# Last stage of a two-layer model: early norms and weight loads, routing in four pieces, the layer gate on a chunk's sum, four activation slots

**Profile.** The page is one execution under the profiler, slowest core; times in us unless marked ns, Lnnn a source line. Parts: engine busy times, 40 slices in busy tenths (PEclk is TensorE's granted clock), DMA queues, the critical chain, the costliest instruction groups (busy, mean ns, idle before and its releaser), DMA issues. The chain is left out here.

```text
span 4723.9 us, 93743 instructions
## 1 busy us (share of the span) xinstructions
PE 4224.1 (89%) x31657; PEld 1769.3 (37%) x31657; DVE 3951.2 (84%) x4470; ACT 3687.0 (78%) x4730; POOL 740.5 (16%) x735
## 2 busy tenths in 40 slices
PE   4899999999999999999999998567999999999988
PEld 2233333333333333333333332353555555555455
DVE  5899999999999999999999999635666666666677
ACT  6899999999999999999999999224444444444466
POOL 1100000000000000000000000223454444444410
PEclk7999999999999999999999999587999999999999
DMA  7311111111111111111111110230000000000000
GB/s 225 106 36 39 31 34 39 35 29 39 37 28 39 39 30 35 39 32 33 39 36 29 39 38 15 82 108 4 3 3 3 2 4 3 3 2 3 16 8 12
DMA packets 82163, 162.65 MB, mean 34 GB/s; under 512 B 18116, under 2 KB 39584, under 8 KB 75332
## 3 DMA queue, kind: packets, MB, share of 16 engines
q1 hardware_dynamic: 79956, 156.38, 14.2%
q0 software_dynamic: 2048, 4.21, 0.3%
HBM read 124.77 MB, written 39.96 MB: 35 GB/s over the span
## 5 line engine op out<-in xcount | busy, mean ns | idle before, releaser
L680 ACT ACTIVATE wave<-ps_steps 128x1024 f32<-128x1024 f32 x2560 | 2489.2, 1461 | 0.9 <-PE ps_steps L636 0.9
L718 DVE SCALAR_TENSOR_TENSOR acc<-wave,acur,acc 128x2048 f32<-128x2048 f32 x1024 | 2410.1, 2354 | 49.5 <-ACT wave L680 13.4
L636 PE MATMUL ps_steps<-mrow,kneg 52*128 52x512 bf16 x5120 | 993.4, 385 | 50.9 <-ACT wave L680 50.9
L636 PE MATMUL ps_steps<-mrow,kst 52*128 52x512 bf16 x5120 | 972.6, 377 | 0.0
L636 PE MATMUL ps_steps<-qst,kneg 52*128 52x512 bf16 x5120 | 972.5, 377 | 0.0
L636 PE MATMUL ps_steps<-qst,kst 52*128 52x512 bf16 x5120 | 972.0, 376 | 0.0
L1555 ACT ACTIVATE pr<-ps_s,nb 128x640 f32<-128x640 f32 (+7 forms) x512 | 375.2, 737 | 547.6 <-DVE nb L1603 546.4
L1579 POOL TENSOR_TENSOR pr<-pr,ri 128x640 f32<-128x640 f32 (+7 forms) x512 | 577.7, 1146 | 664.0 <-DVE ri L1608 663.2
L1603 DVE TENSOR_REDUCE nb<-ps_s 128x1 f32<-128x640 f32 (+7 forms) x512 | 364.2, 753 | 372.8 <-PE ps_s L1438 372.8
L636 PEld LDWEIGHTS ps_steps<-mrow,kneg 52*128 52x128 bf16 x5120 | 245.2, 93 | 1042.4 <-ACT wave L680 1024.5
L668 ACT ACTIVATE wt<-acc 128x2048 f32<-128x2048 f32 x257 | 605.0, 2354 | 3.3 <-DVE acc L718 3.3
(11 more groups left out here) (260 smaller groups left out, 2926.5 us busy)
## 6 DMA issues: line engine op xcount, KB each, us to landing
qst<-qs SPq DMA_DIRECT2D x128, 240.0 KB
qst<-qs SPq DMA_DIRECT2D x128, 160.0 KB
qs<-qp SPq DMA_DIRECT2D x60, 256.0 KB, 3.8
qst<-qs SPq DMA_DIRECT2D x128, 80.0 KB
w<-in_w SPq DMA_DIRECT2D x32, 256.0 KB, 3.1
ks<-kp SPq DMA_DIRECT2D x24, 256.0 KB, 3.6
kst<-ks SPq DMA_DIRECT2D x128, 48.0 KB
kneg<-ks SPq DMA_DIRECT2D x128, 48.0 KB
```

The source lines that it names most:

```text
L636: last = nc.tensor.matmul(ps[:, slot[m], a, :], k, q, start=start, stop=stop, skip_group_check=True)
L680: nc.scalar.activation(wave[:, f, qh, :, :], ps[:, slot[m], :, :], ACT.Sin, scale=TURN).then_inc(sines, 1)
L718: nc.vector.scalar_tensor_tensor(out=total, in0=wave[:, f], scalar=acur[:, w, f:f + 1], in1=total, op0=ALU.mult, op1=ALU.add).then_inc(sum ...
```

**Old kernel.**

| | us |
|---|---|
| median of three executions | 4719.23 (4718.8 to 4728.09) |
| profiled execution: its time / its span | 4725.88 / 4723.9 |
| PE busy over the span | 4224.1 (89%) |
| DVE (VectorE) busy | 3951.2 (84%) |
| ACT (ScalarE) busy | 3687.0 (78%) |
| POOL (GpSimd) busy | 740.5 (16%) |

**Computes.**

```python
h = layernorm(x) * (1 + cb) + sb                # per batch
logits = h @ router_weight                      # 8 experts
w = softmax of the top two logits, scattered to 8 columns
gate, up = (h @ gate_up_proj + bias)            # 8 experts, 128 each
gate = minimum(gate, 7);  up = clip(up, -7, 7)
act  = (up + 1) * gate * sigmoid(1.702 * gate)
down = act @ down_proj + down_proj_bias         # per expert
x = x + gb * sum_e w[:, e] * down[:, e]         # gb per batch and feature
```

**Change tried.** In the attention's drain, the weights of the last stage are loaded once the loop's own loads are done, and chunks 0 and 1 are normed, transposed and modulated. The last stage starts with step 0 at once; batch 0 is scored after step 1 and routed in steps 2 and 3. Later routings are cut into four pieces in four consecutive steps, on TensorE as on VectorE. `up`, `sil`, `upc` and `hid` get four slots; the down matmul comes three steps behind and the sum four. The down weights and biases are used as loaded; a chunk's eight products are summed in an accumulator of its own, the bias is added there, and `finish` multiplies by the layer's gate and adds to `x`. The factor 1/1.702 moves into ScalarE's eviction of `up`.

```diff
+            tail = ((g.tail["wr"][:], g.src["wr1"]), (g.tail["gub"][:], g.src["gub1"]),
+                    (g.tail["dn"][:], g.src["dn1"].rearrange("e i d -> i e d")))
+            for dst, src in tail + tuple((g.tail["gu"][:, e], g.src["gu1"][e]) for e in range(E1)):
+                sp.dma_start(dst, src).then_inc(weights_in, 16)
+            sp.wait_ge(weights_in, 16 * (len(tail) + E1))
...
+            def turn_h(c):
+
+                pe.wait_ge(normed_y, c + 1)
+                for k in range(4):
+                    last = nc.tensor.transpose(ps_s[:, 0, c, P * k:P * (k + 1)], g.tail["hn3"][:, c, k, :], g.ident[:])
+                last.then_inc(turned_h, 1)
...
+                if t >= 6 - g.FIRST:
+                    turn_h(t - (6 - g.FIRST))
...
+            for c in range(g.FIRST):
+                act.wait_ge(veps, c + 1)
+                nc.scalar.activation(g.sd[:, 1, 4 * c:4 * c + 4], g.sd[:, 0, 4 * c:4 * c + 4], ACT.Sqrt).then_inc(root, 1)
+                act.wait_ge(shifted, c + 1)
+                for k in range(4):
+                    t = 4 * c + k
+                    last = nc.scalar.activation(g.tail["hn3"][:, c, k, :], g.x[:, t, :], ACT.Identity, bias=g.sd[:, 3, t:t + 1],
+                                                scale=g.sd[:, 2, t:t + 1])
+                last.then_inc(normed_y, 1)
+            for c in range(g.FIRST):
+                act.wait_ge(turned_h, c + 1)
+                nc.scalar.activation(g.tail["hT1"][:, 0, c, :], ps_s[:, 0, c, :], ACT.Identity, bias=g.mod[:, 1, 3, 0:1],
+                                     scale=g.mod[:, 1, 4, 0:1])
...
+            def eps(c):
+
+                ts = slice(4 * c, 4 * c + 4)
+                v.wait_ge(aggr, 4 * c + 4)
+                nc.vector.tensor_scalar(g.sd[:, 0, ts], g.mv[:, ts, 1], EPS, None, ALU.add).then_inc(veps, 1)
+
+            def turn_over(c):
+
+                ts = slice(4 * c, 4 * c + 4)
+                v.wait_ge(root, c + 1)
+                nc.vector.reciprocal(g.sd[:, 2, ts], g.sd[:, 1, ts]).then_inc(rinv, 1)
+                v.wait_ge(rinv, c + 1)
+                nc.vector.scalar_tensor_tensor(out=g.sd[:, 3, ts], in0=g.mv[:, ts, 0], scalar=-1.0, in1=g.sd[:, 2, ts],
+                                               op0=ALU.mult, op1=ALU.mult).then_inc(shifted, 1)
...
+                if 1 <= t <= g.FIRST:
+                    turn_over(t - 1)
                 if t < g.EARLY:
                     add_y(t)
+                if t < g.FIRST:
+                    eps(t)
...
+    NH = 4
+    LAG = 4
+    DOWN = 3
...
+        N_AT, BIAS_AT = (4, 7), (13, 15)
+        LOGITS_AT, ROUTE_AT, TURN_AT = 8, 12, 6
+        FINISH_AT = (13, 3)
...
-                pe.wait_ge(scaled_db, b + 1)
+                pe.wait_ge(db_in, 16 * TB)
                 side_free(side["bias", c])
-                nc.tensor.matmul(pss[:], wT[:], dbg[:, b % 2, h].rearrange("p t d -> p (t d)"), start=True, stop=True).then_inc(side_mm, 1)
...
-                pe.wait_ge(scaled_dn, c // 2 + 1)
                 for j in range(4):
-                    last = nc.tensor.matmul(psd[:, k % 2, j, :], hid[:, k % 2, P * j:P * (j + 1)], dng[:, c // 2 % 2, e, :],
+                    last = nc.tensor.matmul(psd[:, k % 2, j, :], hid[:, k % NH, P * j:P * (j + 1)], dn[:, e, :],
...
-            turn_h(0)
-            turn_h(1)
-            score(0)
-            for k in range(NK + 2):
+            for k in range(NK + DOWN):
...
+                if k >= DOWN:
+                    down(k - DOWN)
+                if k == 1:
+                    for part in range(4):
+                        score(0, part)
...
-                        if s == LOGITS_AT:
-                            score(b)
+                        if LOGITS_AT <= s < LOGITS_AT + 4:
+                            score(b, s - LOGITS_AT)
...
-            norm(0)
-            norm(1)
-            modulate(0)
-            modulate(1)
             act.wait_ge(cols_set, 3)
-            half_tanh(0)
...
+                if k >= NH:
+                    act.wait_ge(up_cut, k - NH + 1)
+                nc.scalar.activation(up[:, k % NH, :], psu[:, k % 2, :], ACT.Identity, bias=bcol[:, 1, e:e + 1],
+                                     scale=1.0 / GALPHA).then_inc(up_out, 1)
+                if k >= NH:
+                    act.wait_ge(hid_done, k - NH + 1)
                 act.wait_ge(gate_low, k + 1)
-                nc.scalar.activation(sil[:, k % 2, :], low[:, k % 2, :], ACT.Silu, bias=bcol[:, 2, 0:1], scale=-GALPHA).then_inc(silu, 1)
...
+                if k == FIRST_TANH:
+                    half_tanh(0)
...
-            nc.gpsimd.tensor_scalar(gbs[:], g.bc[:, 5], 1.0 / GALPHA, None, ALU.mult).then_inc(gbs_set, 1)
-            pool.wait_ge(gbs_set, 1)
-            pool.wait_ge(dn_in, 16)
-            for b in range(B):
-                if b >= 2:
-                    pool.wait_ge(down_mm, 2 * E1 * (b - 1))
-                nc.gpsimd.tensor_tensor(dng[:, b % 2], dn[:], gbs[:, b:b + 1, :].to_broadcast([P, E1, D]), ALU.mult).then_inc(scaled_dn, 1)
-                if b == 0:
-                    pool.wait_ge(db_in, 16 * TB)
-                if b >= 2:
-                    pool.wait_ge(side_mm, side["bias", 2 * b - 3] + 1)
-                nc.gpsimd.tensor_tensor(dbg[:, b % 2].rearrange("p h t d -> p (h t) d"), db[:].rearrange("p h t d -> p (h t) d"),
-                                        g.bc[0:TB * E1, 5, b:b + 1, :].to_broadcast([TB * E1, TB, D]), ALU.mult).then_inc(scaled_db, 1)
...
+            def route(b, part):
+
+                if part == 0:
+                    v.wait_ge(logits, 4 * (b + 1))
+                    done(nc.vector.tensor_copy(lg[:], psl[:, 0:TB * E1].rearrange("p (t e) -> p t e", e=E1)))
+                    for t in range(TB):
+                        nc.vector.max(top[:, t, :], lg[:, t, :]).then_inc(maxes, 1)
+                    v.wait_ge(maxes, 2 * TB * b + TB)
+                    done(nc.vector.tensor_tensor(col[:, 0, :], top[:, :, 1], top[:, :, 0], ALU.subtract))
+                elif part == 1:
+                    for t in range(TB):
+                        nc.vector.max_index(idx[:, t, :], top[:, t, :], lg[:, t, :]).then_inc(maxes, 1)
+                    v.wait_ge(maxes, 2 * TB * (b + 1))
+                    done(nc.vector.tensor_copy(idf[:], idx[:]))
+                elif part == 2:
+                    for k in range(2):
+                        done(nc.vector.tensor_tensor(hot[:, k], iob, wide(idf[:, :, k]), ALU.is_equal))
+                else:
+                    v.wait_ge(tanhs, b + 1)
+                    done(nc.vector.tensor_scalar(col[:, 2, :], col[:, 1, :], -0.5, 0.5, ALU.mult, ALU.add))
+                    done(nc.vector.tensor_scalar(col[:, 3, :], col[:, 1, :], 0.5, 0.5, ALU.mult, ALU.add))
+                    for k in range(2):
+                        done(nc.vector.tensor_tensor(hot[:, k], hot[:, k], wide(col[:, 2 + k, :]), ALU.mult))
+                    nc.vector.tensor_tensor(wt[:, b], hot[:, 0], hot[:, 1], ALU.add).then_inc(weights, 1)
+                    v.wait_ge(weights, b + 1)
...
+                v.wait_ge(summed, 16 * (c // 2) + BIAS_AT[c % 2] - LAG + 1)
+                ac = acc[:, c % 2].rearrange("p t d -> p (t d)")
+                nc.vector.tensor_tensor(ac, ac, pss[:], ALU.add).then_inc(side_done, 1)
...
+            def finish(c):
+
+                v.wait_ge(summed, E1 * (c + 1))
+                ac, xc = acc[:, c % 2], g.x[:, 4 * c:4 * c + 4, :]
+                nc.vector.tensor_tensor(ac, ac, g.bc[:, 5, c // 2:c // 2 + 1, :].to_broadcast([P, 4, D]), ALU.mult).then_inc(scaled, 1)
+                v.wait_ge(scaled, c + 1)
+                nc.vector.tensor_tensor(xc, xc, ac, ALU.add).then_inc(joined, 1)
...
+                if k >= NH:
+                    v.wait_ge(hid_done, k - NH + 1)
+                nc.vector.tensor_scalar(upc[:, k % NH, :], up[:, k % NH, :], (1.0 - GLIM) / GALPHA, (1.0 + GLIM) / GALPHA,
...
+                    out, part, w = acc[:, c % 2, j, :], psd[:, k % 2, j, :], wt[:, c // 2, 4 * (c % 2) + j, e:e + 1]
+                    if e == 0:
+                        if c >= 2:
+                            v.wait_ge(joined, c - 1)
+                        last = nc.vector.tensor_scalar(out, part, w, None, ALU.mult)
+                    else:
+                        last = nc.vector.scalar_tensor_tensor(out=out, in0=part, scalar=w, in1=out, op0=ALU.mult, op1=ALU.add)
...
+                if k == 2:
+                    for part in range(3):
+                        route(0, part)
+                if k == 3:
+                    route(0, 3)
                 if k >= LAG:
                     total(k - LAG)
+                if s == FINISH_AT[1] and k >= 16:
+                    finish(2 * (k // 16) - 1)
...
-                    if b < B and s == ROUTE_AT:
-                        best_two(b)
-                        weigh(b)
+                    if b < B and ROUTE_AT <= s < ROUTE_AT + 4:
```

(120 more changed lines are left out.)

18 lines of the change are left out of this document (3 added, 15 removed).

**Estimate beforehand.** The last stage was taken as a 64-step pipeline with TensorE nearly full, losing time only at known places. Savings of 14 + 15 + 6 + 4 less 3 gave 36 us, so 4719 - 36 = 4683 us, range 4668 to 4700.

**Effect.** New time over old: 0.9963, so close to no change.

The changed kernel takes 4709.23 us (median of ten executions, 4698.2 to 4715.85), the kernel before 4726.01 us in the ten executions beside them: a ratio of 0.9963, interval 0.9954 to 0.9971. It is faster by 16.8 us, where 36 were forecast, and lies above the stated range.

A forecast was written before the change was run, and what follows sets the result against it.

The forecast's parts named there:

- The start: Opening of the last stage: norms, weights, transposes move ahead, scores behind two gate/up pairs, no first-step wait for routing; 14 us saved.
- Routing: Three later routings: four pieces, a lag of four and four slots stop VectorE's routing draining the pipeline; 5 us each, 15 saved.
- GpSimd: Last stage: two products no longer stretched beside GpSimd's weight scaling; 3 us each with the wait after, 6 us saved.
- deeper slots: Every step of the last stage: deeper slots take out some short waits; 4 us saved.
- Given back: VectorE's new passes (11 us, mostly idle time), last pair behind the last sum 1.4 us, drain norming perhaps 1.5; 3 us lost.
- The way named for the other side: Last stage: VectorE as full as TensorE, its drain wait delays output projection, stalls in every chunk; about 4735 us; slower 0.02.

**Why the prediction was wrong.**

**The size of the gain was wrong, not its sign.** 36 us were forecast and 16.8 us measured (4709.23 against 4726.01 us). The main cause of the gain is the opening of the last stage, 14.5 us. The main cause of the shortfall is that the longer lags left the slack between VectorE's sum and the down matmul that waits for it at one step: with two steps the stage takes 202.0 us instead of 229.4. A stage time is that of one profiled execution, from VectorE's first instruction in the last stage to the end (245.5 us before, 229.4 after). The lead is how much sooner after that first instruction the changed kernel begins ScalarE's eviction of the gate in the same one of the 16 steps of a batch.

**The start: right in size, but not all of it was kept.** 14 us were forecast from norms, transposes and routing leaving the front of the stage. The eviction of the first gate leads by 14.5 us. With the norms of the first two chunks put back into the stage it took 7.7 us more (237.1 against 229.4), so that part is theirs. It includes the clock: over the first 10 us of the stage the granted clock was 0.50 before and 1.00 after, and the first gate pair took 2.06 and 1.10 us. The other 6.8 us come from scores and routing that now run behind the first steps. The first down matmul, forecast 7 to 8 us into the stage, came at 9.4 us with one more gate/up pair ahead of it, and at 7.0 us when the down matmul stood two steps behind as before. The prediction put no price on the routing of the first batch at its new place: it stops TensorE for 2.91 us there, and the lead falls from 15.2 us at step 5 to 11.2 at step 9.

**Routing: the step that failed.** The prediction said that four pieces, a lag of four and four slots would keep VectorE's routing from draining the pipeline, worth 15 us. The old holes did go: up to step 12 the lead grows by 7.4, 8.1 and 8.0 us in the first three batches (from step 9, 1 and 0), 23.5 us together, of which 4.6 are GpSimd's part below. But new holes of the same kind stand right behind them, at steps 13 to 1, and take 5.0, 3.8 and 6.8 us back, 15.6 together. So 3.3 us are left of the 15, and the first routing at its new place costs as much again (4.0 us, above). In the new holes the bias add and the new gate pass (the multiplication by the layer's gate and the addition to `x`) share a step with a routing piece, 3.4 us of VectorE's time beside the step's own work; with the gate pass of even chunks moved away from that step, the stage took 222.6 us. With the whole routing in one block again it took 229.3 us against 229.4: in sum the pieces gave nothing. Where the granted clock was 1.00 in both, in the second batch, the block took 20.2 us from step 12 to step 1 and the pieces 18.3; elsewhere a fall of the clock ate that up.

**Why slots and lag did not help.** The prediction took TensorE as nearly full between the holes and put 4 us on deeper slots. The slots that close the loop are not the activation's but the two of the down product in PSUM: a down matmul waits for the sum two steps older. VectorE works in program order, so that sum stands behind a clip of `up`, which waits for ScalarE's eviction of an up matmul, which stands behind an earlier down matmul on TensorE. The change delays the down matmul by a step and the sum by a step, so the loop is as tight as before, and every burst of VectorE's work still stops TensorE. With the sum alone one step sooner, nothing else of weight changed, the kernel took 4684.68 us (0.9912 of before, 0.9896 to 0.9929), the stage 202.0 us instead of 229.4, and the steps without routing 2.63 us instead of 2.96. With two slots and the old lags in the changed kernel the stage took 231.8 us, so four slots with both lags longer gave 2.4 us, not the 4 forecast, where 27.4 us lay one number away. The waits can be read from the changed kernel's chain, in steps without routing:

```profile
4664.77 1.13 PE tpsd L1859 x8
...
4666.76 0.87 PE tpsu L1874 x2
4667.63 0.02 issue
4667.65 0.70 ACT up L1954
4668.35 0.02 issue
4668.37 0.06 DVE upc L2072
...
4668.72 0.02 DVE hid L2081
...
4669.32 1.13 DVE acc L2096 x4
4670.45 0.14 issue
4670.58 1.13 PE tpsd L1859 x8
4671.71 0.86 PE tpsg L1871 x2
```

Up matmul, its eviction, clip, sum, down matmul: 5.8 us from one down matmul of this chain to the next (4664.77 to 4670.58), two steps on, which is the 2.9 us of a step. With the sum one step sooner the same chain reaches over three steps. By these rows that is an estimated 1.9 us a step, less than the 2.6 us of TensorE's own matmuls, and 2.63 us was measured. TensorE's row nevertheless showed it busy for 19.24 us of the 20 from 4660 to 4680 us. That the figure can mislead is a rule of the Trainium skill, Perfetto Trace Analysis, section "Identifying the Most-Contended Engine": the matmuls' busy share is a poor measure of the room left, and the busy share of weight loads is one of the two better ones. The traces agree: the weight loads' busy time was 10.38 us in those 20 us, and 12.55 us in 20 us of the run with the sum sooner, where the matmuls were busy for all 20.00.

**GpSimd: right in kind, 4.6 us instead of 6.** Before, two products beside GpSimd's weight scaling took some 2.8 us in place of about 0.7; without that work the lead grows by 2.1 and 2.5 us at those two places (step 4 of the second and third batch). The first of them, VectorE's and GpSimd's timelines of the kernel before:

```profile
4561.31 2.83 DVE L2043 TENSOR_TENSOR hid<-upc,sil 128x512 f32<-128x512 f32 x1
```

```profile
4561.00 2.60 POOL L1949 TENSOR_TENSOR dbg<-db,bc 64x1024 f32<-64x1024 f32 x1
```

The product, 0.31 us later to start, ended at 4564.14 us, after GpSimd's instruction (4563.60). This is in line with the Trainium skill, SBUF — State Buffer, section "SBUF: two separate sides", by which a VectorE instruction with two SBUF inputs and a GpSimd instruction that reads SBUF lock each other out for the whole of one of them; the product has two SBUF inputs, and the traces agree.

**Given back: 3.8 us, where 3 were forecast.** From the last gate eviction to the end took 10.5 us before and 14.0 us after, 3.5 us more, since the sum stands a step later and the gate pass of the last chunk (0.70 and 0.69 us) behind it; 1.4 us had been allowed. The drain grew by 0.3 us against the kernel before, where 1.5 had been allowed; with the norms taken out of it again it was 1.4 us shorter. The new passes on VectorE had been put mostly in its idle time. Not all fell there: the even chunks' gate pass is part of the pile at step 13 counted above, and the stage was 6.8 us shorter with it elsewhere, in large part since the clock then did not fall.

**The way named for the other side**, VectorE as full as TensorE with stalls in every chunk at 4735 us, was half right. The stalls in every chunk came, but VectorE was not full (busy for 14.80 us of the 20 from 4660 to 4680 us): the order of the waits held TensorE, and the pace that it sets, 2.9 us a step, was already the kernel's before.

**What to carry to other kernels.**

In a software pipeline, write down for each pair of buffer slots in which step the reader frees it and in which the writer takes it. Only the difference of the two is slack, so a longer lag of the writer alone adds slack, and a longer lag of both ends adds none; here one step of difference was worth 27.4 us, and four slots with both ends moved 2.4 us. Before cutting a block of side work into pieces, see what else stands in the steps that the pieces go to.

**What the runs showed that was not expected.**

- With two steps of slack in the down product's slots, TensorE ran through VectorE's 4.3 us routing block (4619.44 to 4623.70 us in the run with the sum sooner and the routing in one block) almost untouched, at 2.6 us a step (gate 0.86, up 0.86, down 0.89 us).
- A short hole can cost more than itself, and need not. TensorE stood idle for 1.87, 1.88 and 1.88 us at the same place in three batches. Its timeline at the first and the second:

```profile
4521.88 1.13 PE L1859 MATMUL tpsd<-dn,hid 128*128 128x128 f32 x8 [1.87 <-DVE acc L2096]
4522.94 2.07 PE L1850 MATMUL tpss<-db,wT 64*128 64x512 f32 x2
```

```profile
4577.76 1.13 PE L1859 MATMUL tpsd<-dn,hid 128*128 128x128 f32 x8 [1.88 <-DVE acc L2096]
4578.82 1.12 PE L1850 MATMUL tpss<-db,wT 64*128 64x512 f32 x2
```

Behind the first and the third the granted clock was 0.52 (4525 to 4530 us) and 0.60 (4635 to 4640 us), and a gate pair took 2.00 us in place of 0.86, the lower level of 1.2 GHz in place of 2.4; behind the second, of the same length, the clock stayed at 1.00. By the Trainium skill, TensorE: Matmul & The Clock Gate, section "Part 1: The HAM clock gate", the low level is the default and activity lifts it. The trace agrees in that the clock was low only after idle time and rose again under the matmuls that followed. One execution does not show why the first and third fell and the second did not.

- The part of the program ahead of the last stage differed by up to 16 us between profiled executions, as much as the whole effect of the change. Only the stage by itself, or many executions, shows an effect of this size.
